# New orders for the steps of four engines in a two-layer decoder

## What was changed

The lists of calls on TensorE, ScalarE, VectorE and GpSimd are put in a new order behind the fixed beginning. No step is added, removed or altered. The order of the search and of the last adds on VectorE stays, as does SyncE's list. The parts of the diff that matter most, by engine:

```diff
 # TensorE, beginning
+            refill()
             transpose_xn(0, 0, 0)
-            refill()
             transpose_xn(0, 1, 1)
             product(0, 0)
             columns()
             product(1, 0)
             product(0, 1)
             product(1, 1)
-            product(1, 2)
+            ssm_operands()
             product(0, 2)
             context(0)
+            power(1)
+            product(1, 2)
+            power(2)
+            power(3)
             context(1)
-            ssm_operands()
+            values0(0)
+            power(4)
+            power(5)
+            values0(1)
             keys0(0)
             keys0(1)
-            values0(0)
-            power(1)
-            power(2)
-            values0(1)
-            power(3)
-            power(4)
-            power(5)
+            power(6)
             scores(0)
             scores(1)
-            power(6)
+            transpose_probs(0)
             transpose_values(0)
             scores(2)
-            transpose_probs(0)
             transpose_probs(1)
...
 # TensorE, end of the first attention
             transpose_probs(13)
-            keep_fed(3)
+            outputs_by_token(0)
+            sums_by_token(0)
             weigh_values(6)
-            keep_fed(1)
-            sums_by_token(0)
-            keep_fed(1)
-            outputs_by_token(0)
             transpose_probs(14)
             transpose_probs(15)
+            keys_values1(0)
+            weigh_values(7)
             keep_fed(3)
-            weigh_values(7)
-            keys_values1(0)
+            keep_fed(1)
+            keep_fed(1)
+            keep_fed(3)
             keys_values1(1)
...
 # TensorE, state scan
             widen(0, 0)
             widen(0, 1)
+            keys_values1(8)
             widen(0, 2)
-            keys_values1(8)
+            keys_values1(9)
             read_out(0)
+            keys_values1(10)
             transpose_xn(3, 1, 6)
-            keys_values1(9)
+            keys_values1(11)
             inject(1)
             widen(1, 0)
-            keys_values1(10)
             widen(1, 1)
+            keys_values1(12)
             widen(1, 2)
-            keys_values1(11)
+            keys_values1(13)
             read_out(1)
...
 # TensorE, second cross-attention
             scores1(3)
+            transpose_probs1(1)
             weigh_values1(0)
             scores1(4)
-            transpose_probs1(1)
+            scores1(5)
+            weigh_values1(1)
+            transpose_probs1(2)
             project_out(0)
-            weigh_values1(1)
-            scores1(5)
-            transpose_probs1(2)
-            project_out(1)
             weigh_values1(2)
             transpose_probs1(3)
+            project_out(1)
+            scores1(6)
             project_out(2)
             weigh_values1(3)
-            scores1(6)
+            scores1(7)
+            transpose_probs1(4)
             project_out(3)
...
 # ScalarE, beginning
+            ssm_operands()
             project(0, 2)
+            context(0)
+            power(1)
             project(1, 2)
-            context(0)
+            power(2)
+            power(3)
             context(1)
-            keys0(0)
-            ssm_operands()
-            power(1)
-            keys0(1)
-            power(2)
+            power(4)
+            power(5)
             widen_keys(0)
             widen_keys(1)
-            power(3)
-            power(4)
             widen_queries()
+            power(6)
+            keys0(0)
+            keys0(1)
+            exponentials(0)
             align_values()
...
 # VectorE, first attention
             row_max(0)
+            subtract_max(0)
             row_max(1)
-            subtract_max(0)
+            row_max(2)
             subtract_max(1)
-            row_max(2)
+            row_max(3)
             subtract_max(2)
...
 # VectorE, first cross-attention
             cross0_sub(0)
+            sums_inverse(1)
             cross0_prob(0)
-            sums_inverse(1)
...
 # VectorE, second cross-attention
             subtract_max1(3)
+            probs1(3)
             subtract_max1(4)
             add1(0)
-            probs1(3)
+            subtract_max1(5)
             add1(1)
             probs1(4)
-            subtract_max1(5)
+            subtract_max1(6)
             add1(2)
-            subtract_max1(6)
+            subtract_max1(7)
...
```

More of the change, by code:

```diff
@@ L588, in _ @@
             add_part(1, 2, 0)
+            root(3, 0)
             add_part(1, 2, 1)
@@ L620, in _ @@
             root(5, 1)
+            add_bias(0)
+            add_bias(1)
             weigh_probs(0)
@@ L1119, in _ @@
             product(1, 1)
-            product(1, 2)
+            ssm_operands()
             product(0, 2)
             context(0)
+            power(1)
+            product(1, 2)
+            power(2)
+            power(3)
             context(1)
-            ssm_operands()
+            values0(0)
+            power(4)
+            power(5)
+            values0(1)
             keys0(0)
             keys0(1)
-            values0(0)
-            power(1)
-            power(2)
-            values0(1)
-            power(3)
-            power(4)
-            power(5)
+            power(6)
             scores(0)
             scores(1)
-            power(6)
+            transpose_probs(0)
             transpose_values(0)
             scores(2)
-            transpose_probs(0)
             transpose_probs(1)
+            scores(3)
+            weigh_values(0)
+            transpose_probs(2)
+            transpose_probs(3)
             transpose_values(1)
[L1142 to L1145, removed]
+            transpose_probs(4)
             weigh_values(1)
-            transpose_probs(4)
             transpose_probs(5)
@@ L1164, in _ @@
             transpose_probs(13)
-            keep_fed(3)
+            outputs_by_token(0)
+            sums_by_token(0)
             weigh_values(6)
-            keep_fed(1)
-            sums_by_token(0)
-            keep_fed(1)
-            outputs_by_token(0)
             transpose_probs(14)
             transpose_probs(15)
+            keys_values1(0)
+            weigh_values(7)
             keep_fed(3)
-            weigh_values(7)
-            keys_values1(0)
+            keep_fed(1)
+            keep_fed(1)
+            keep_fed(3)
             keys_values1(1)
+            transpose_xn(1, 0, 7)
             keys_values1(2)
-            transpose_xn(1, 0, 7)
+            cross0_q(0)
             keys_values1(3)
-            cross0_q(0)
-            keep_busy(4, 2)
             cross0_scores(0)
-            keep_busy(4, 3)
-            outputs_by_token(1)
             sums_by_token(1)
             keep_busy(4, 2)
+            outputs_by_token(1)
+            keys_values1(4)
             cross0_transpose(0)
             cross0_values(0)
-            keys_values1(4)
+            keep_busy(4, 3)
             keys_values1(5)
+            keep_busy(4, 2)
             keys_values1(6)
@@ L1195, in _ @@
             cross0_q(1)
+            gate(0)
+            cross0_scores(1)
             up0_third(0, 0)
-            cross0_scores(1)
-            gate(0)
+            up0_third(0, 1)
             up0_first(0, 0)
-            up0_third(0, 1)
+            up0_first(0, 1)
             cross0_transpose(1)
+            up0_first(0, 2)
             cross0_values(1)
-            up0_first(0, 1)
-            up0_first(0, 2)
             gate_transpose(0)
+            up0_third(0, 2)
             down0(0, 0)
+            down0(0, 1)
             up0_first(0, 3)
-            up0_third(0, 2)
-            down0(0, 1)
             up0_third(0, 3)
+            up0_third(0, 4)
+            up0_first(0, 4)
+            transpose_xn(2, 1, 7)
+            up0_first(0, 5)
             down0(0, 2)
-            transpose_xn(2, 1, 7)
-            up0_third(0, 4)
             down0(0, 3)
-            up0_first(0, 4)
-            gate(1)
[L1217 to L1221, removed]
+            up0_third(0, 5)
+            up0_first(0, 6)
+            up0_first(0, 7)
+            down0(0, 4)
+            up0_third(0, 6)
+            gate(1)
+            up0_third(0, 7)
             down0(0, 5)
-            up0_first(0, 7)
-            up0_third(0, 7)
             up0_third(0, 8)
+            up0_first(0, 8)
             down0(0, 6)
+            up0_third(1, 0)
+            up0_first(1, 0)
             down0(0, 7)
-            up0_first(0, 8)
-            up0_first(1, 0)
-            up0_third(1, 0)
+            up0_first(1, 1)
+            up0_third(1, 1)
             gate_transpose(1)
@@ L1233, in _ @@
             down0(1, 0)
-            up0_first(1, 1)
-            up0_third(1, 1)
             up0_first(1, 2)
+            up0_first(1, 3)
             up0_third(1, 2)
+            up0_third(1, 3)
             down0(1, 1)
-            up0_first(1, 3)
+            up0_first(1, 4)
+            up0_first(1, 5)
             down0(1, 2)
-            up0_first(1, 4)
```

(190 more changed lines are left out.)

31 lines of the change are left out of this document (10 added, 21 removed).

## What the kernel has to compute

```python
x = x + _L0_attn_ref(_layernorm(x), ...)           # causal attention, 16 heads of width 8
x = x + _L0_xattn_ref(_layernorm(x), ctx_768, ...) # cross-attention, one head of 128
x = x + _L0_ffn_ref(_layernorm(x), ...)            # top 2 of 8 experts and a shared one, silu gate
x = x + _L1_attn_ref(_layernorm(x), ...)           # s_t = A s_(t-1) + B x_t; gelu(C s); norm
x = x + _L1_xattn_ref(_layernorm(x), ctx_768, mask, ...) # cross-attention, 8 heads of 64, mask
x = x + _L1_ffn_ref(_layernorm(x), ...)            # 8 experts, top-capacity routing, gelu
```

## The kernel as it stood

| | |
|---|---|
| median of 3 runs | 253.02 us (252.97 to 253.03) |
| span of the profiled execution | 251.2 us |
| TensorE matmuls busy | 235.4 us (94%) |
| VectorE busy | 172.5 us (69%) |
| ScalarE busy | 142.2 us (57%) |
| GpSimd busy | 79.1 us (32%) |
| granted TensorE clock | 1.00 of full speed in every stretch of 10 us |

### One profiled run, no edit

The page is one execution under the profiler, slowest core; times in us unless marked ns, Lnnn a source line. Parts: engine busy times, 40 slices in busy tenths (PEclk is TensorE's granted clock), DMA queues, the critical chain, the costliest instruction groups (busy, mean ns, idle before and its releaser), DMA issues.

```text
span 251.2 us, 5580 instructions
## 1 busy us (share of the span) xinstructions
PE 235.4 (94%) x2036; PEld 158.7 (63%) x2041; DVE 172.5 (69%) x574; ACT 142.2 (57%) x297; POOL 79.1 (32%) x137
## 2 busy tenths in 40 slices
PE   8997899999899999999998899999798999999995
PEld 8546577765454666665664545497676576579765
DVE  5472899855958724644326999788645888778995
ACT  0756698953345759765764366665565635433360
POOL 4897910010110656438583131282410000000000
PEclk9999999999999999999999999999999999999999
DMA  4888960406900000000000000000000000000002
GB/s 135 177 194 244 305 168 3 133 36 159 271 2 0 3 3 0 1 0 3 0 1 3 0 1 3 0 5 3 4 0 4 0 0 0 3 1 0 3 0 84
DMA packets 22343, 12.23 MB, mean 49 GB/s; under 512 B 11320, under 2 KB 21309, under 8 KB 22317
## 3 DMA queue, kind: packets, MB, share of 16 engines
q1 hardware_dynamic: 21277, 11.53, 16.8%
q0 software_dynamic: 80, 0.20, 0.8%
q10 hardware_dynamic: 960, 0.16, 0.4%
HBM read 8.74 MB, written 3.15 MB: 47 GB/s over the span
## 4 chain that ended last, share of the span: by engine, by line
PE 48%; DVE 2%; ACT 2%; issue 1%; POOL 0%; DVEq 0%
PE bank L1060 11%; PE bank L1072 10%; PE bank L982 3%; PE bank L1045 3%; PE bank L943 2%; PE bank L963 2%; PE bank L1032 2%; PE bank L924 2%; PE bank L682 1%; PE bank L685 1%; PE bank L1018 1%; PE bank L911 1%; PE bank L1008 1%; PE bank L792 1%; PE bank L660 1%
## 5 line engine op out<-in xcount | busy, mean ns | idle before, releaser
L448 POOL TENSOR_TENSOR rs<-rs,halves 128x4 f32<-128x4 f32 x14 | 14.3, 1022 | 78.0 <-DVE rs L1841 62.1
L524 POOL TENSOR_TENSOR X<-X,att 128x128 f32<-128x128 f32 x72 | 30.6, 460 | 13.1 <-ACT att L1533 13.1
L1060 PE MATMUL bank<-XT,Wb 128*128 128x512 f32 x64 | 29.6, 597 | 0.0
L2001 DVE SCALAR_TENSOR_TENSOR att<-bank,cols,att 128x512 f32<-128x512 f32 x18 | 13.5, 749 | 22.6 <-ACT att L1522 16.6
L1072 PE MATMUL bank<-Wb,att 128*128 128x128 f32 x224 | 27.4, 278 | 0.0
L1072 PEld LDWEIGHTS bank<-Wb,att 128*128 128x128 f32 x224 | 25.9, 192 | 1.5 <-issue 0.8
L1573 ACT ACTIVATE att<-bank 128x512 f32<-128x512 f32 x32 | 18.0, 601 | 8.3 <-PE bank L1060 8.1
L1533 ACT ACTIVATE att<-bank,comb 128x128 f32<-128x128 f32 x72 | 20.2, 379 | 4.1 <-PE bank L943 3.8
L943 PEld LDWEIGHTS bank<-W2a,att 128*128 128x128 f32 x144 | 18.2, 191 | 6.2 <-issue 4.3
L1522 ACT ACTIVATE att<-bank,cols 128x512 f32<-128x512 f32 x18 | 12.6, 698 | 12.8 <-DVE att L2001 7.4
L1581 ACT ACTIVATE big<-bank 128x512 f32<-128x512 f32 x14 | 8.4, 597 | 18.9 <-PE bank L1072 18.9
(11 more groups left out here) (233 smaller groups left out, 476.8 us busy)
## 6 DMA issues: line engine op xcount, KB each, us to landing
o_scratch<-big SPq DMA_DIRECT2D x2, 512.0 KB, 2.8
Wb<-in_L_ffn_W SPq DMA_DIRECT2D x1, 1024.0 KB, 5.5
Wb<-in_L_ffn_W SPq DMA_DIRECT2D x8, 128.0 KB, 5.2
X<-in_x SPq DMA_DIRECT2D x2, 256.0 KB, 3.1
k_scratch<-QKVT SPq DMA_DIRECT2D x1, 512.0 KB, 4.1
q_scratch<-QKVT SPq DMA_DIRECT2D x1, 512.0 KB, 5.0
Wb<-k_scratch SPq DMA_DIRECT2D x1, 512.0 KB, 4.9
v_scratch<-QKVT SPq DMA_DIRECT2D x1, 512.0 KB, 6.7
```

Of the source, the lines that this page charges most:

```text
L448: nc.gpsimd.tensor_tensor(rs[:, 0, cut], rs[:, 1, cut], halves[:, :], ALU.pow).then_inc(l_root[h], 1)
L524: nc.gpsimd.tensor_tensor(X[:, h * HT + t, :], X[:, h * HT + t, :], part0[:, i % 2, t, :], ALU.add).then_inc(f_acc, 1)
L1060: mm(bank[i % 4][:, :], W1b[:, e, f * P:(f + 1) * P], XT[:, half(h)], start=True, stop=True).then_inc(m_up, 1)
L2001: V.scalar_tensor_tensor(hid0[:, i % 2, :], bank[2 + i % 2][:, :], cols[:, 14 + e:15 + e], sil0[:, :], ALU.add, ALU.mult).then_inc(f_h, 1)
```

## Measured

New time over old: 0.9878, so faster.

The kernel with the new orders takes 249.87 us, the median of 4 runs (249.79 to 250.20), against 253.00 us (252.89 to 253.03) for the kernel before on the same chip: a ratio of 0.9878, with a 95% interval of 0.9864 to 0.9892. The span of the profiled execution falls from 251.2 to 248.1 us.

The account below looks back on a forecast made before the run. The prediction took TensorE, busy 235.4 of 251.2 us, to bound the kernel. Gains of 0.7 + 0.6 + 0.8 + 0.9 = 3.0 us less 0.3 us of new waits took 253.0 to 250.3 us, range 247.8 to 253.0 us.

Parts of the forecast that it names:

- All of TensorE's work stays, and only its idle time can be won: Whole kernel: TensorE, busy 235.4 of 251.2 us, keeps all its work; a new order wins or loses only idle time.
- The first scores start 0.7 us sooner with the powers ahead: Before the first scores: powers of A between the context transposes let ScalarE widen q sooner; scores start 0.7 us sooner.
- The 0.6 us wait of the third scores is filled: First attention: subtract_max(0) directly behind row_max(0) and transpose_probs(0) ahead of scores(2) fill that step's 0.6 us wait.
- Projections between the steps of the state scan fill 0.8 us: State scan: keys_values1 projections between its three steps fill TensorE's 0.8 us wait for VectorE's copies.
- The new stagger of the second cross-attention removes the 0.9 us wait: Second cross-attention: weigh_values1 and project_out staggered anew remove TensorE's 0.9 us wait for ScalarE's copy.
- 0.3 us of new waits: State scan: estimated loss of 0.3 us, because projections also go ahead of read_out, on which VectorE's layer norm hangs.
- in the worst case 253.6 us, if the projections delay VectorE's state chain: State scan: three projections delay VectorE's chain by 3.6 us less 0.8 us, ending near 253.6 us; slower by over 0.2%: 0.14.

## Looking back

### Why the time was near the forecast and the sum was not

**The main cause is a stretch to which the forecast gave nothing.** The new order of the three engines between the last weighing of values in the first attention and the transposition of the first gate, put into the kernel before by itself, takes it from 253.07 to 250.91 us: 2.15 of the 3.1 us. There VectorE runs two serial chains, and TensorE's next useful step hangs on the end of one. VectorE's timeline before:

```profile
56.35 1.12 DVE L1848 TENSOR_SCALAR XN<-X,mv,rs 128x128 f32<-128x128 f32 x4 [1.17 <-POOL rs L448]
...
63.59 0.55 DVE L1931 RECIPROCAL rO<-bank 128x64 f32<-128x64 f32 x1
64.24 0.69 DVE L1950 TENSOR_TENSOR XN<-bank,rO 128x512 f32<-128x512 f32 x1
...
74.47 0.42 DVE L1959 TENSOR_REDUCE sm<-bank 128x4 f32<-128x256 f32 x1 [2.90 <-PE bank L864]
```

And after, in the whole change:

```profile
54.84 1.12 DVE L1848 TENSOR_SCALAR XN<-X,mv,rs 128x128 f32<-128x128 f32 x4 [1.17 <-POOL rs L448]
...
60.52 0.56 DVE L1931 RECIPROCAL rO<-bank 128x64 f32<-128x64 f32 x1
...
62.09 0.68 DVE L1950 TENSOR_TENSOR XN<-bank,rO 128x512 f32<-128x512 f32 x1
...
71.58 0.19 DVE L1853 TENSOR_REDUCE rv<-bank 128x4 f32<-128x32 f32 x1 [2.17 <-PE bank L890]
```

The whole change enters this stretch some 0.8 us ahead already, so its rows show more than the stretch itself gives. The numbers below are of the kernel before with this stretch alone in the new order.

- First half of the tokens: with outputs_by_token(0) and sums_by_token(0) ahead of weigh_values(6) and the fillers, the layer norm (L1848) is 0.69 us earlier (55.66 us), and transpose_xn(1, 0) can stand one place sooner without a wait. With only the order behind keys_values1(1) changed, and so the layer norm not brought forward, it waited 0.37 us and took 0.38 us longer.
- Second half: the fillers moved behind weigh_values(7) let the store of its outputs start at 54.60 instead of 55.16 us. sums_inverse(1) ahead of cross0_prob(0) moves the reciprocal (L1931) from 63.59 to 61.33 us, into time in which VectorE would wait for the exponential. The output of the attention (L1950) comes 1.33 us earlier (62.91 us), and with it the two layer norms and cross0_q(1) (1.35 us).
- The gate: with gate(0) ahead of up0_third(0, 0) and cross0_scores(1), VectorE idles 2.17 instead of 2.90 us before its next work, and gate work and softmax fill each other's waits. This part alone brings the time from 252.91 to 252.29 us.

Within each of the three the moves were not tried singly, so which of them counts is read from the traces and not shown.

On TensorE, from keys_values1(1) to gate_transpose(0), the kernel before is busy 23.41 of 25.54 us and the whole change 22.17 of 23.11 us with the same steps. So of the 2.43 us gained there, about half is idle time and half is busy time. Most of the idle half stood in the list of TensorE's waits of the kernel before, in the columns step waiting, releaser, us in total, times, longest us:

```profile
PE bank L881 <- ACT QKVT L1507: 0.9, 2, 0.5
...
PE bank L864 <- ACT QKVT L1498: 0.6, 1, 0.6
```

After, the first is 0.5 us, once, and the second is gone: keys_values1(3) stands where TensorE waited for the queries (L864), and up0_first(0, 2) where it waited for the second half's probabilities (L881).

The parts act together: the reorderings on either side of keys_values1(1) gave 0 and 0.55 us each by itself, and with the gate's 0.6 they leave 1.0 of the 2.15 us to their combination. The traces put most of that on the wait of 0.37 and the stretch of 0.38 us in the first point of the list: with the second side alone TensorE needed 15.77 us from keys_values1(1) to cross0_q(1), with the whole stretch 14.88 us.

Step by step, the forecast of 250.3 us for a measured 249.87:

- **All of TensorE's work stays, and only its idle time can be won.** The work stays, but busy time fell from 235.4 to 233.6 us with the same instructions, so it was no floor. One place shows how: the eight transposes ahead of cross0_q(1) took 2.18 us before, where they start 0.40 us behind the first of the two layer norms that write their inputs (69.62 against 69.22 us), and 1.80 us after, where they start 0.78 us behind it (67.83 against 67.05). Other transposes got longer, though (four at 154.23 us are busy 1.10 us, where 0.66 us is enough with nothing to hold them up), and all transposes of a layer norm's output together are busy 9.6 us in both orders, so where the 1.8 us come from as a whole stays open. The forecast took 235.4 us as fixed and added up three of the listed waits; the two lines of 0.9 and 0.6 us above, in the stretch that mattered, it left out.
- **The first scores start 0.7 us sooner with the powers ahead.** Right: 0.80 us. ScalarE widens the queries at 24.74 instead of 25.55 us. Before, it was not busy with a power when VectorE took them at 24.85 us, but stood waiting 1.02 us for TensorE's product of one, whose copy then ran from 25.17 us.
- **The 0.6 us wait of the third scores is filled.** It went, but the transposition put ahead of it now waits 0.79 us for ScalarE's exponentials. The lead of 0.80 us falls to 0.61 by keys_values1(1), where this and the step before had forecast 1.3 us. The new order of this beginning alone took 252.24 us against 253.07, 0.8 us; its interval, 0.5 to 1.5 us, does not exclude 1.3.
- **Projections between the steps of the state scan fill 0.8 us.** TensorE's wait for VectorE's copies there was halved, to 0.4 us, and nothing came of it. VectorE's chain sets this stage: from the first state copy to the end of the addition to x it takes 24.3 us before (128.99 to 153.31) and 24.4 us after (125.84 to 150.24). Copies and widenings wait for each other in turn there (VectorE waits 2.19 and 1.01 us for TensorE), so a projection in the gap does not shorten the chain; it only saves TensorE time behind it, where TensorE waits for VectorE anyway. The stage even lost 0.90 us, 0.76 of it by the moved bias additions (last section).
- **The new stagger of the second cross-attention removes the 0.9 us wait.** About right in size, 0.73 us, but not by that wait: it is gone, two of 0.8 us are new, and 0.46 of the 0.73 us is busy time (24.40 of 26.58 us before, 23.94 of 25.85 after, with the same steps). The stage before had lost 0.90 us, and all of the new order behind the gate, alone, gave only some 0.3 us at full clock.
- **0.3 us of new waits, and in the worst case 253.6 us, if the projections delay VectorE's state chain.** They did not: that chain took 0.1 us longer. The loss came by another way, through GpSimd.

So 0.6 + 0.8 us of the sum did not come, the 0.9 us was eaten by a loss of 0.90 us, and 2.15 us that the sum did not have came instead. That the total lay 0.4 us from the measured time is a cancellation, and so luck.

### What to carry to other kernels

In a reordering, read the whole list of waits by stretches, and look in each for the serial chain of the other engine and for what starts it: ordinary steps ahead of fillers, a store started 0.56 us sooner and a short instruction placed into a wait made up the stretch that gained most here. Before a wait is counted as a gain, follow the chain of its releaser through the stage; where the releaser sets the pace behind it (VectorE is busy 9.6 of 10 us in the state scan of the kernel before, 140 to 160 us), filling the wait gave nothing, and a step moved ahead of a waiting one may simply wait in its stead. Divide a large reordering by stretches and run each alone, and run neighbours together too, since a move may only pay once another has brought its input forward.

### What the runs showed that was not expected

**An addition on GpSimd slows the layer norm on VectorE.** With the new order GpSimd adds a bias to x while VectorE computes the layer norm that TensorE waits for. VectorE's and GpSimd's timelines after:

```profile
153.00 1.94 DVE L1848 TENSOR_SCALAR XN<-X,mv,rs 128x128 f32<-128x128 f32 x4
```

```profile
152.82 1.27 POOL L532 TENSOR_TENSOR X<-X,bo 128x512 f32<-128x512 f32 x1
...
155.02 1.26 POOL L532 TENSOR_TENSOR X<-X,bo 128x512 f32<-128x512 f32 x1 [0.93 <-DVE XN L1848]
```

The instructions of that line on VectorE, 140 to 162 us, with lowest, median and highest ns of one:

```profile
L1848 DVE TENSOR_SCALAR XN<-X,mv,rs x8: 335/340/1171, 143.5 to 154.6; 128x128 f32<-128x128 f32 x8
```

One of the eight takes 1171 ns where the median takes 340: the first of the four, from 153.00 us. GpSimd's addition starts 0.18 us sooner and ends 0.08 us sooner (154.09 against 154.17 us). With the new order behind the gate alone, one again took 1174 ns beside the addition. With the additions moved back to 160.57 us and nothing else changed, the four took 1.11 us and TensorE's next projections started 0.76 us sooner. Not every instruction is held: in the kernel before, the reductions and the subtraction that VectorE ran beside the additions at 165.71 us took 0.68 and 0.69 us, as elsewhere. The Trainium skill, page "SBUF — State Buffer", section "Who interferes with whom", says that the two engines share one port pair, and that a VectorE instruction in a mode that uses both ports contends with GpSimd: whichever issues first has the pair for its whole instruction, and the other is blocked. The trace agrees in that the addition started first and the one instruction ended just behind it, 1171 - 340 = 831 ns late; which mode it ran in, no run here shows. End to end the run with the additions back, 249.49 us (249.11 to 250.15), can't be told from the 249.87 us of the whole change. In one profiled execution of each, the lead of 0.77 us stays to the last matmuls (240.90 against 241.67 us), so the additions may well cost the kernel that much, but the timed runs do not show it.

**Half the clock at 26 to 30 us.** In one execution of 253.61 us, of a kernel with the beginning of the kernel before, whose median was 252.36, the stretches of 1 us show (length, TensorE's busy us with its instructions, granted clock; the last two columns are of the DMA engines):

```profile
25.00:26.00 1.00, 0.42 (x3) 1.00 0.93 312
26.00:27.00 1.00, 1.00 (x7) 0.79 1.06 324
27.00:28.00 1.00, 1.00 (x8) 0.50 1.12 310
...
29.00:30.00 1.00, 1.00 (x6) 0.51 1.20 300
```

The granted clock falls to 0.50, the 1.2 GHz level, as the first scores run, behind a microsecond in which TensorE waited 0.58 us for ScalarE's copy of a power and was busy for 0.42 us; it is back at 1.00 from 30 us. Eight products of the scores take 1.85 us there instead of 1.13. What sets such an execution apart is not shown: the profiled execution of the kernel before was busy for the same 0.42 us in the same microsecond and kept the full clock. Seven more executions, of the kernel before and of variants that keep its beginning, have the same mean clock of 0.992 or 0.993 on record and were 1.4 to 2.4 us longer; where in them the clock fell, no trace shows. None was among the 17 timed runs with the new beginning, but with three in 55 of the kernel before that may be chance.
